# Last slots written out, opening and border reordered, wide matmul operands put at multiples of 128 bytes

**Trace summary.** One profiled execution on the slowest core, in us unless ns is written; L12 is line 12 of the kernel. 1 busy time (PEld: TensorE's weight loads), 2 busy tenths in 40 slices (PEclk: granted clock), 3 DMA queues, 4 the chain that ended last, 5 costly groups with the idle time before them and its releaser, 6 DMA issues. The chain is left out here.

```text
span 1658.6 us, 29661 instructions
## 1 busy us (share of the span) xinstructions
PE 1588.7 (96%) x11188; PEld 1122.3 (68%) x11188; DVE 1188.5 (72%) x1831; ACT 1115.1 (67%) x1454; POOL 711.1 (43%) x668
## 2 busy tenths in 40 slices
PE   6999999999999999999999999988699999999995
PEld 4756675676676667667666756754478888888884
DVE  5677667758757766875776676888587777777873
ACT  5597678668667767866876776678145656565654
POOL 2033105303411520440341053346178878897886
PEclk8999999999999999999999999999799999999998
DMA  4100202200210220220022022001612222222211
GB/s 169 52 26 1 78 1 78 77 1 26 77 52 1 77 77 2 67 86 2 2 77 77 1 78 77 27 26 51 162 32 83 83 77 83 82 84 78 74 52 51
DMA packets 49175, 95.75 MB, mean 58 GB/s; under 512 B 3552, under 2 KB 3872, under 8 KB 49056
## 3 DMA queue, kind: packets, MB, share of 16 engines
q1 hardware_dynamic: 38944, 76.29, 14.5%
q10 hardware_dynamic: 10112, 17.69, 2.9%
HBM read 60.38 MB, written 33.59 MB: 57 GB/s over the span
## 5 line engine op out<-in xcount | busy, mean ns | idle before, releaser
L764 DVE SCALAR_TENSOR_TENSOR feat<-feat,phases 128x1024 f32<-128x1024 f32 x256 | 300.8, 1216 | 177.0 <-ACT feat L657 176.9
L657 ACT ACTIVATE feat<-phases 128x1024 f32<-128x1024 f32 x256 | 248.3, 1024 | 147.1 <-PE phases L510 125.5
L664 ACT ACTIVATE feat<-feat 128x1024 f32<-128x1024 f32 x256 | 271.7, 1062 | 67.6 <-DVE feat L764 58.8
L383 POOL TENSOR_TENSOR xt_hi<-xt_raw,singles 128x512 fp32r<-128x512 f32 x60 | 69.0, 1180 | 526.6 <-PE bank L502 491.9
L670 ACT ACTIVATE feat<-feat 128x1024 f32<-128x1024 f32 x256 | 255.7, 1045 | 5.1 <-DVE feat L771 5.1
L771 DVE TENSOR_SCALAR feat<-feat 128x1024 int32<-128x1024 int32 x256 | 198.7, 780 | 45.7 <-ACT feat L664 45.1
L396 POOL TENSOR_TENSOR res<-res,bo_all 128x512 f32<-128x512 f32 x60 | 72.1, 1226 | 182.2 <-DMA res<-x 182.1
L598 PE MATMUL kv_sum<-feat,kv_cols 128*32 128x512 f32 x1024 | 124.3, 603 | 0.0
L572 PE MATMUL kv_sum<-feat,v 128*32 128x256 f32 x2048 | 123.8, 382 | 0.0
L500 PE MATMUL bank<-xt_hi,win_hi 128*128 128x512 f32 x256 | 108.7, 425 | 8.5 <-DVE win_lo L713 8.5
L1232 ACT ACTIVATE xs<-xs,shift,rstd 128x512 f32<-128x512 f32 x96 | 71.4, 806 | 67.3 <-POOL shift L1107 67.3
(11 more groups left out here) (204 smaller groups left out, 3678.7 us busy)
## 6 DMA issues: line engine op xcount, KB each, us to landing
normed<-res SPq DMA_DIRECT2D x32, 513.0 KB, 4.2
xt_raw<-xT SPq DMA_DIRECT2D x15, 1024.0 KB, 7.1
res<-x SPq DMA_DIRECT2D x30, 512.0 KB, 4.1
xs<-normed SPq DMA_DIRECT2D x24, 513.0 KB, 3.9
out<-xs ACTq DMA_DIRECT2D x24, 512.0 KB, 2.8
feat<-normed SPq DMA_DIRECT2D x8, 513.0 KB, 3.8
out<-feat ACTq DMA_DIRECT2D x8, 512.0 KB, 2.8
xt_raw<-ctx SPq DMA_DIRECT2D x8, 256.0 KB, 3.4
```

What stands on the lines that cost most here:

```text
L657: act.activation(feat[2 * (w % 2) + p][:, 0, :], phases[:, 2 * p:2 * p + 2, :].rearrange("p h n -> p (h n)"), ACT.Identity, bias=ROUND).th ...
L664: act.activation(f[:, 1, :], f[:, 0, :], ACT.Sin, scale=-TWO_PI).then_inc(sin_done, 1)
L764: dve.scalar_tensor_tensor(f[:, 0, :], f[:, 0, :], ROUND, phases[:, 2 * p:2 * p + 2, :].rearrange("p h n -> p (h n)"), ALU.subtract, ALU.s ...
```

**Old kernel.**

- median of three runs: 1659.92 us (1659.71 to 1660.7)
- the profiled execution: its time, its span: 1660.41 us, 1658.6 us
- TensorE matmul busy: 1588.7 us (96%)
- TensorE weight load busy (overlaps): 1122.3 us (68%)
- VectorE, ScalarE, GpSimd busy: 72%, 67%, 43%
- mean granted TensorE clock: 0.984 of full speed

**Reference program.**

```python
q, k, v = x @ Wq.T + bq, x @ Wk.T + bk, x @ Wv.T + bv          # 16 heads of 32
f = lambda a: concat([cos(p), sin(p)]) / sqrt(128)             # p = a @ proj / sqrt(32), 32 -> 128
x = layernorm(x + (f(q) @ (f(k).T @ v)) @ Wo.T + bo)           # linear attention, per head
h = rmsnorm(x, g_res) @ W_in.T + b_in
table = decayed_running_sum(rmsnorm(ctx, g_init)[..., :512])   # 64 patches per batch
x = layernorm(x + h + table[patch_of(token)])
x = layernorm(x + quant6(x) @ quant6(Wf).T + bias)             # 6-bit values, one scale per 32 features
```

**Modification.** In five places the order or the operands of the work change; the matrix products are the same.

- Buffers of at least 128 elements a row begin at multiples of 128 bytes; buffers shared by both parts keep their places. Before, small buffers among them left the inputs (xt) and the low and high parts 32, 64 or 96 bytes past one.
- Opening: the loads of the small constants move from ScalarE's queue to the sync queue behind the weights, and VectorE waits for them in the last batch instead of at the start.
- Border: the context of the first batch is squared, scaled and made into its table in attention's tail; the residual weight's scaling moves from the tail into the last batch, and the last weight's quantising one slot ahead. The layer norm's powers become five steps from eight, of which the normalising waits for one.
- Products start on the high parts, and wait for the low parts only at the last third.
- End: the last slots are written out as five, in which the last pair's layer norm precedes the older pair's product, and its quantising is done by VectorE.

```diff
+ALIGN = 128
...
-        15: [..., norm(0, 0), norm(0, 1), ("ends",), W(1, 0),
-             ("repeats",), W(1, 1), W(1, 2), W(1, 3), stats(1), norm(1, 0), norm(1, 1)],
+             ("repeats",), W(1, 1), ("context",), W(1, 2), W(1, 3), stats(1), ("table",), norm(1, 0), norm(1, 1), ("parts",)],
...
-        sb = lambda name, shape, dt=F32: ctx.enter_context(nc.sbuf_tensor(name, shape, dt))
+        sb = lambda name, shape, dt=F32: ctx.enter_context(nc.sbuf_tensor(name, shape, dt, align_bytes=ALIGN if shape[-1] >= P else 32))
...
             def powers(k, last=False):
-                step(1, pool.tensor_tensor(shifted, var, eps[:, 0, :], ALU.add))
-                step(2, pool.tensor_tensor(rstd, shifted, half_power[:, 0, :], ALU.pow))
...
-                step(7, pool.tensor_tensor(scale, rstd, inv, ALU.mult))
+                pool.tensor_tensor(scale, spread_var, half_power[:, 0, :], ALU.pow).then_inc(ln_step, 1)
+                pool.tensor_tensor(shifted, var, eps[:, 0, :], ALU.add).then_inc(ln_step, 1)
+                pool.tensor_tensor(root, spread_var, half_power[:, 1, :], ALU.pow).then_inc(ln_step, 1)
...
                 if mode == "tail":
                     add_last_bias()
-                    residual_weight(i - 1)
                     powers(2 * i - 2)
+                    pool.wait_ge(squared, 1)
+                    pool.tensor_tensor(shifted_square, mean_square, rms_eps, ALU.add).then_inc(context_scaled, 1)
...
                     quantise_weight()
+                    residual_weight(i)
                 powers(2 * i - 1)
...
-            dve.wait_ge(const_in, CONSTS)
-            dve.tensor_copy(lens_f[:], lens_i[:]).then_inc(lens_ready, 1)
             dve.wait_ge(bias_in, BIASES)
...
+def closing_steps(s):
+    return (
+        [("quant", -3), ("lin", -1, 0), ("lin", -1, 1), ("means", 0), ("norms", 0), ("scale", -2), ("ffn", -4, 0), ("ffn", -4, 1),
+         ("back", -3, 0), ("back", -3, 1)],
+        [("bias", -3), ("quant", -2), ("means", 0), ("norms", 0), ("scale", -1), ("ffn", -3, 0), ("ffn", -3, 1),
+         ("back", -2, 0), ("back", -2, 1)],
+        [("bias", -2), ("means", 0), ("norms", 0), ("quant", -1), ("ffn", -2, 0), ("ffn", -2, 1), ("back", -1, 0), ("back", -1, 1)],
+        [("bias", -1), ("means", 0), ("norms", 0), ("ffn", -1, 0), ("ffn", -1, 1)],
+        [("means", 0), ("norms", 0)],
+    )[s]
...
                     elif kind == "lin":
-                        freed(last_use, place(mode, ("turn", k, t)))
-                        product(b[:], turn_hi[t], turn_lo[t], win_hi, win_lo, False)
+                        freed(last_use)
+                        wait(pe, hi_ready, i * hi_order.n + hi_place(mode, ("turn", k, t)) + 1)
+                        high_product(b[:], turn_hi[t], win_hi, win_lo)
+                        freed(place(mode, ("turn", k, t)))
+                        low_product(b[:], turn_lo[t], win_hi, False)
```

More of the change, by code:

```diff
@@ L256, in attention @@
         win_in, win_scaled, win_hi_done, win_split = sem("win_in"), sem("win_scaled"), sem("win_hi_done"), sem("win_split")
+        context = kept.xt_raw[0:PATCHES, 0:2, :].rearrange("p a n -> p (a n)")
+        squares = win_stage[0:PATCHES, 0:2, :].rearrange("p a n -> p (a n)")
+        patch, table = kept.xt_raw[0:PATCHES, 2, :], kept.xt_raw[:, 3, :]
+        table_parts = kept.fold[:, 0:D].bitcast(F32R)
+        mean_square, shifted_square, context_inv = (singles[0:PATCHES, n:n + 1] for n in (3, 4, 5))
+        rms_eps, minus_half = singles[0:PATCHES, 6:7], half_power[0:PATCHES, 0, 0:1]
+        squared, context_scaled, patch_ready, table_done, table_read = (sem("squared"), sem("context_scaled"), sem("context_patch"),
+                                                                       sem("context_table"), sem("context_read"))
+        table_hi = sem("context_hi")
         x_last_in, wf_hi_done = sem("x_last_in"), sem("wf_hi_done")
@@ L327, in batch @@
                         sp.dma_start(stage[m], w.rearrange("(k p) o -> p k o", p=P)).then_inc(w_in[m], 16)
+                    for to, of in const_loads:
+                        sp.dma_start(to, of).then_inc(const_in, 16)
                     load_xt(1)
@@ L401, in powers @@
                 var = moments[:, :, 1]
-                shifted, rstd, vr, square, inv, scale = (ln[:, n, :] for n in range(6))
+                spread_var, scale, shifted, rstd, root = (ln[:, n, :] for n in (0, 5, 1, 2, 3))
                 base = k * LN_STEPS
[L405 to L408, removed]
-                step(1, pool.tensor_tensor(shifted, var, eps[:, 0, :], ALU.add))
-                step(2, pool.tensor_tensor(rstd, shifted, half_power[:, 0, :], ALU.pow))
[L411 to L414, removed]
-                step(7, pool.tensor_tensor(scale, rstd, inv, ALU.mult))
+                pool.wait_ge(var_ready, k + 1)
+                pool.tensor_tensor(scale, spread_var, half_power[:, 0, :], ALU.pow).then_inc(ln_step, 1)
+                pool.tensor_tensor(shifted, var, eps[:, 0, :], ALU.add).then_inc(ln_step, 1)
+                pool.tensor_tensor(root, spread_var, half_power[:, 1, :], ALU.pow).then_inc(ln_step, 1)
+                pool.wait_ge(ln_step, base + 3)
+                pool.tensor_tensor(rstd, shifted, half_power[:, 0, :], ALU.pow).then_inc(ln_step, 1)
+                pool.wait_ge(ln_step, base + 4)
                 if last:
@@ L614, in batch @@
                         pe.matmul(kv_sum[0:PATCHES, 0, 0:BATCH], triangle_sb[:], lens_f[:], start=True, stop=True).then_inc(ends_summed, 1)
+                    elif kind == "table":
+                        pe.wait_ge(patch_ready, 1)
+                        pe.wait_ge(ends_step, 1)
+                        pe.matmul(out_part[0], kept.decay[:], patch, start=True, stop=True).then_inc(table_done, 1)
                     elif kind == "repeats":
@@ L682, in batch @@
                         act.activation(att_parts(w // GROUPS - CHUNKS, w % GROUPS, mode)[0], out_part[w % len(out_part)], ACT.Identity).then_inc(hi_ready, 1)
+                    elif kind == "context":
+                        act.wait_ge(kept.context_in, 16)
+                        act.wait_ge(win_split, KD)
+                        act.activation(squares, context, ACT.Square, scale=DCTX ** -0.5, accum_out=mean_square).then_inc(squared, 1)
+                    elif kind == "parts":
+                        act.wait_ge(table_read, 1)
+                        act.activation(table_parts, table, ACT.Identity).then_inc(table_hi, 1)
                     elif kind == "wf":
@@ L746, in batch @@
                         low_parts(s[1])
-                    if mode == "last" and s == ("cos", 3):
+                    if mode == "last" and s == ("cos", 2):
                         weight_peaks()
-                    elif mode == "last" and s == ("cos", 4):
+                    elif mode == "last" and s == ("cos", 3):
                         weight_steps(0)
[L751 to L754, removed]
+                    elif mode == "last" and s[0] == "cos" and 4 <= s[1] <= 7:
+                        weight_ties(s[1] - 4)
+                        if s[1] < 7:
+                            weight_steps(s[1] - 3)
                     kind, own = s[0], batch_of(i, s)
@@ L819, in batch @@
                         dve.wait_ge(stats_done, TPC * (k + 1))
+                        wait(dve, ln_step, LN_STEPS * k)
                         dve.tensor_scalar(counted, stats[:, 0, 0:1], 1.0, None, ALU.mult)
@@ L837, in batch @@
                         dve.tensor_tensor(wlo["v"][:, m, :], b[:], whi["v"][:, m, :].bitcast(F32), ALU.subtract).then_inc(bank_free, 1)
+                    elif kind == "context":
+                        dve.wait_ge(context_scaled, 2)
+                        dve.wait_ge(constants_in, 16 * 3)
+                        dve.scalar_tensor_tensor(patch, context[:, 0:D], context_inv, kv_cols[0:PATCHES, 1, :], ALU.mult, ALU.mult).then_inc(patch_ready, 1)
+                    elif kind == "table":
+                        dve.wait_ge(table_done, 1)
+                        dve.tensor_tensor(table, out_part[0], kv_cols[:, 0, :], ALU.add).then_inc(table_read, 1)
+                    elif kind == "parts":
+                        dve.wait_ge(table_hi, 1)
+                        low = slice(PATCHES, P)
+                        dve.tensor_tensor(table_parts[low, :], table[low, :], table_parts[low, :].bitcast(F32), ALU.subtract)
                     elif kind == "ends":
@@ L906, in slot_order @@
         return (
-            [("select",), ("turn", 0), ("patch",), ("count",), ("table",), ("choose",), ("turn", 1), ("means",), ("norms",)],
+            [("select",), ("turn", 0), ("count",), ("turn", 1), ("choose",), ("means",), ("norms",)],
             [("lin", 0), ("lin", 1), ("means",), ("turn", 0), ("norms",), ("turn", 1)],
@@ L916, in slot_order @@
         )[s]
[L917 to L923, removed]
-        )[s]
     if s % PPB == PPB - 2:
@@ L932, in slot_order, with by_vector @@
```

(86 more changed lines are left out.)

68 lines of the change are left out of this document (39 added, 29 removed).

**Estimate beforehand.** The prediction took TensorE, busy 96% of the span, to bound the kernel, with gains only at opening, border and end: 1659.9 - 5 - 5.5 - 6.5 = 1643 us, range 1629 to 1653.

**Outcome.** About level: a run takes 0.39% less time than it did.

The changed kernel takes 1655.9 us (median of 11 runs, 1653.59 to 1658.47) where the kernel before, timed beside it, takes 1661.14 us (11 runs, 1658.61 to 1664.3). The ratio is 0.9961, with a 95% interval from 0.9951 to 0.9971: 5.2 us faster, where 17 us had been forecast. The profiled executions differ by 5.8 us of span.

A forecast was written before the change was run, and what follows sets the result against it.

The forecast's parts named there:

- Opening: First phase matmuls waited 6.0 us for the keys, VectorE standing behind small constant loads; moving the wait gains 5 us.
- Border: Between the two parts: 5.3 us of chain to the table matmuls moves into attention's tail; net gain 5.5 us.
- End: After 1620 us TensorE idles 16.3 us; final normalise and store keep some 10 us; gain 6.5 us of the rest.
- The sum: Whole kernel: 1659.9 less 5, 5.5 and 6.5 gives 1643 us; gains only at opening, border and end.
- The shorter power chain on GpSimd returns a little: Border: the shorter power chain on GpSimd gives back a little of the tail's cost; no separate size.
- The places of the operands: Products with moving operand off or on a 128-byte multiple take 399 and 396 ns; alignment counted as nothing, range leaves room.
- The way to a slower kernel: Last batch: residual weight's scaling on GpSimd delays norms and TensorE over 20 us, ending near 1665 us; slower 0.05.

**Why the prediction was right in its direction and wrong in its size.**

The main cause: opening, border and end were shortened by 14.9 us, where 17 us had been forecast, and 9.0 us of it were given back in the two steady stretches, for which the forecast allowed nothing: 6.2 us in the first part's loop and 2.8 us in the second part's products. In the loop TensorE was busy 4.7 us less, but idle 10.9 us more (20.6 us against 9.6). The part of this loss that one experiment gives back is VectorE waiting for GpSimd: an operation on four numbers a partition that the shorter power chain gave to VectorE takes 0.17 us alone and 1.25 us beside GpSimd's split of the input, in six of its sixteen cases, ahead of the feature work that TensorE needs. With this operation alone moved to GpSimd the kernel took 1651.4 us, a ratio to before of 0.9926 (0.991 to 0.9943) where the whole change had 0.9961 (0.9951 to 0.9971), and the loop fell from 996.9 to 991.6 us (990.7 before).

- The sum, which let the steady loops keep their time: this step failed. "The shorter power chain on GpSimd returns a little" counted what GpSimd saves, and not what VectorE was given for it: of the 10.9 us of added idle time in the loop 4.6 us went when the operation went. As much came with the new places of the operands alone (9.6 to 14.2 us on the kernel before); some 2 us are not explained.
- The places of the operands, "I count nothing for it": this failed too, in both directions. It rested on the mean durations of two products, 399 and 396 ns, which differ in both operands, and took 3 ns for nothing. The change is of that size: with the new places alone, the old schedule kept, a product of the first part (wo_hi, att_lo) fell from 398 to 390 ns and one of the second (wf_lo, back_hi) rose from 397 to 400 ns. In the loop the same matmuls kept TensorE busy 976.3 us after and 981.0 us before (981.3 us with the old places under the new schedule), but the gain was spent on waiting: with the new places alone the loop took 990.9 us against 990.7. In the second part the 27 pairs took 372.7 us in place of 369.9, and 370.1 us with the old places, whatever the order of the products. The new places alone made the kernel before slower, 1666.8 us against 1663.0.
- Opening, forecast 5 us by taking VectorE from behind the constant loads: 6.2 us at the first batch's key sums. The wait of 6.0 us is gone, and 2.9 us of waiting for the keys come back later; TensorE's idle time fell by 4.2 us up to there. The other 2.0 us are the same matmuls in less busy time, at a mean clock of 0.98 in place of 0.95, which the forecast did not price.
- Border, forecast 5.5 us net by making the first table inside attention's tail: 5.9 us at the fifth pair, but not by that path, so that the match is luck. The forecast had no number for what the tail pays or the shorter power chain returns. From the second part's first transposition to its first linear product 3.4 us were saved, not the 5.3 us read from the chain, and the tail in which the table is made now became 3.7 us longer (22.8 us for 19.1), TensorE waiting 4.7 us for the patch in it; it took 23.6 to 23.9 us in the five other kernels with the new schedule, and 22.1 us with the new places under the old one, so that part of its growth may not be the table's. The lead came from the end of the last batch, 65.4 us in place of 73.7: TensorE was idle 3.6 us less and busy 4.7 us less, at a clock of 1.00 in place of 0.93. The schedule does this and not the places of the operands: the same stretch took 65.6 to 67.1 us in the five other kernels with the new schedule and 75.1 us with the new places under the old one. Which of its edits does it was not taken apart. Another 2.2 us were lost between the first linear product and the fifth pair, where the clock between 1200 and 1220 us was 0.83 after and 1.00 before.
- End, forecast 6.5 us with VectorE quantising the last pair: the size was off, 2.8 us. The forecast's own account leaves 6.3 us, 16.3 us idle less 10 us for the final normalise and store, and supposes that all of it goes. From the last pair's table matmul to the last matmul the stretch fell from 41.0 to 37.6 us, and the rest grew from 9.6 to 10.2 us. VectorE's operations on the last pairs ran beside GpSimd's bias additions and took 1.77, 1.66 and 1.59 us in place of 0.69; with the additions cut to one column they took 0.69 us, and the stretch fell by 2.2 us more. The rest of the difference was not taken apart.
- The way to a slower kernel, the residual weight's scaling ahead of a norm on GpSimd: it did not hold up the last batch by the 20 us named; the stretch from the eighth batch's key sums to the table matmul that closes the second part's first linear product became shorter (95.5 us against 103.9).

With the operation moved and the old places put back as well, the kernel took 1650.0 us, a ratio of 0.9924, no better in total than with the operation alone moved (0.9926): with the operation gone, the new places' pace is worth something in the loop (991.6 us against 994.1 us with the old ones, of which an estimated 1.6 us come from a lower clock in that trace), and they cost 2.5 us in the second part. Why the second part's products are slower at the new places is open; no run took their operands apart. The traces show where: 2.0 of the 2.8 us lie in the last product, whose matmuls follow each other at 237 ns in place of 234.

**What to carry to other kernels.**

Before a small operation is moved to VectorE, look at what GpSimd runs at that moment: its price can be that of waiting for GpSimd, here 1.25 us for 0.17, and it is paid by all that stands behind it in VectorE's queue. In a loop in which TensorE is busy 99% of the time, take the lead of each stretch from the same matmul in both traces, and look at the waits and the granted clock inside it before a forecast that matches its length is called right; a faster pace of TensorE is worth only what the engines that feed it can follow. Test a change of addresses by itself, since it can help one loop and harm another.

**What was not expected of the hardware.**

- The place of operands changes the pace of matmuls of the same shape by half to three quarters of a per cent, up in one loop (busy 981.0 to 976.3 us) and down in another (27 pairs in 369.9 and 372.7 us).
- A few tens of nanoseconds decide a meeting. In the fifth batch before the change, a feature operation of VectorE began 16 ns ahead of GpSimd's second split instruction and took 0.69 us; after it, it began 56 ns behind and took 1.53 us.
- The loop of the same first part took 996.9, 999.4 and 1001.2 us in three profiled kernels that differ only in the second part. The granted clock fell nowhere in the first of these loops, in one place in the second (0.91 between 560 and 580 us) and in two in the third, each time after TensorE had waited 1.88 to 2.07 us for VectorE. So a single trace settles a loop's length to some 4 us and not better, and the clock of its windows has to be compared with it.
